# A fused four-layer graph kernel: the result written by four indirect row scatters per step from GpSimd instead of one plain transfer from SyncE

## The edit

SyncE no longer stores. GpSimd gets a new last piece `x_store`: a small tensor operation on 128x4, then four indirect transfers, one for each graph, each of 128 rows of 512 bytes whose row numbers stand in a column of the tile `row_of`. VectorE advances the row numbers by 512 in each step (in float32, then a copy to uint32) ahead of `f1_add`, after the previous step's four scatters have landed.

```diff
-    (4, "f1_lo2_5"), (2, "g1_bias"), (0, "g0_add")]
+    (4, "f1_lo2_5"), (2, "g1_bias"), (0, "g0_add"), (5, "x_store")]
 SP_ORDER = [
-    (0, "x_load"), (0, "g0_adj"), (5, "x_store"), (1, "g1_adj")]
+    (0, "x_load"), (0, "g0_adj"), (1, "g1_adj")]
...
-            def x_store(g):
-                sp.wait_ge(f1["x_ready"], g + 1)
-                sp.dma_start(out_groups[g], x4[:, :, :]).then_inc(x_out, 16)
...
+            nc.gpsimd.iota(row_of_f32[:, :], pattern=[[N, GB]], base=-GB * N, channel_multiplier=1,
+                           allow_small_or_imprecise_dtypes=True).then_inc(row_base_ready, 1)
...
+            def x_store(g):
+                pool.wait_ge(f1["x_ready"], g + 1)
+                pool.wait_ge(row_of_ready, g + 1)
+                earlier(pool, row_seen_done, g)
+                nc.gpsimd.tensor_tensor(row_seen[:, :], eps_sb[:, :], minus_half[:, :], ALU.mult)\
+                    .then_inc(row_seen_done, 1)
+                for b in range(GB):
+                    nc.gpsimd.indirect_dma_start(
+                        out=out_rows, out_offset=bass.IndirectOffsetOnAxis(ap=row_of[:, b:b + 1], axis=0),
+                        in_=x4[:, b, :], in_offset=None).then_inc(x_out, 16)
...
             def f1_tail(g):
+                if isinstance(g, int) and g == 0:
+                    dve.wait_ge(row_base_ready, 1)
+                else:
+                    dve.wait_ge(x_out, 16 * GB * g)
+                V.tensor_scalar(row_of_f32[:, :], row_of_f32[:, :], float(GB * N), None, ALU.add)\
+                    .then_inc(row_step_done, 1)
+                dve.wait_ge(row_step_done, g + 1)
+                V.tensor_copy(row_of[:, :], row_of_f32[:, :]).then_inc(row_of_ready, 1)
                 dve.wait_ge(f1["sum_flipped"], g + 1)
                 dve.wait_ge(x3_held_ready, g + 1)
                 if not isinstance(g, int) or g >= 1:
-                    dve.wait_ge(x_out, 16 * g)
+                    dve.wait_ge(x_out, 16 * GB * g)
                 V.tensor_tensor(flat(x4), flat(x3_held), gate_bank[:, :], ALU.add).then_inc(f1["x_ready"], 1)
```

More of the change, by code:

```diff
@@ L254, in four_layer_kernel @@
                 "sum_ready", "sum_flipped", "x_ready")})
+        row_of = sb("row_of", [P, GB], mybir.dt.uint32)
+        row_of_f32 = sb("row_of_f32", [P, GB])
+        row_seen = sb("row_seen", [P, GB])
+        row_of_ready = sem("row_of_ready")
+        row_seen_done = sem("row_seen_done")
+        row_base_ready = sem("row_base_ready")
+        row_step_done = sem("row_step_done")
         first_in = sem("first_in")
@@ L286, in four_layer_kernel @@
         adj_groups = adj.rearrange("(g b) n m -> g n b m", b=GB)
-        out_groups = out.rearrange("(g b) n d -> g n b d", b=GB)
+        out_rows = out.rearrange("b n d -> (b n) d")
         def per_graph(tile, b, width=N):
@@ L364, in adj_load @@
                 return piece
-            def x_store(g):
-                sp.wait_ge(f1["x_ready"], g + 1)
-                sp.dma_start(out_groups[g], x4[:, :, :]).then_inc(x_out, 16)
-            pieces = {"x_load": x_load, "g0_adj": adj_load("g0"), "g1_adj": adj_load("g1"),
-                      "x_store": x_store}
+            pieces = {"x_load": x_load, "g0_adj": adj_load("g0"), "g1_adj": adj_load("g1")}
             def load_weights():
@@ L382, in _ @@
             run(sp, SP_ORDER, pieces, [load_weights], after=1)
-            sp.wait_ge(x_out, 16 * GROUPS)
+            sp.wait_ge(x_out, 16 * B)
         @block.gpsimd
         def _(pool):
+            nc.gpsimd.iota(row_of_f32[:, :], pattern=[[N, GB]], base=-GB * N, channel_multiplier=1,
+                           allow_small_or_imprecise_dtypes=True).then_inc(row_base_ready, 1)
             nc.gpsimd.memset(ones16[:, :], 1.0)
@@ L534, in _ @@
                       "f0_hold": hold_x1, "g0_add": add_mixed,
-                      "g1_bias": add_bias, "p1_parts": gate_parts}
+                      "g1_bias": add_bias, "p1_parts": gate_parts, "x_store": x_store}
             for k in ("g0", "p0"):
```

## The computation

```python
x = x + relu(softmax(mask(leaky_relu(src + dst))) @ Wh)        # graph attention
x = x + relu-FFN of the one expert (of 32) with the highest logit
x = x + softmax(mask(leaky_relu(src + dst))) @ hidden + bias   # graph attention
x = x + weighted sum of the best two of six three-matmul experts
return x                                                       # (128, 128, 128) float32
```

## Baseline

| quantity | value |
|---|---|
| measured time, median of 2 | 1577.16 us (1576.54 to 1577.78) |
| span of the profiled execution | 1576.3 us |
| VectorE (DVE) busy | 1412.4 us (90%) |
| TensorE (PE) busy | 1337.2 us (85%) |
| ScalarE (ACT) busy | 1024.8 us (65%) |
| GpSimd (POOL) busy | 936.3 us (59%) |
| store of `x4`, from issue to landing | 2.3 us, 32 times |
| DMA queue of SyncE and ScalarE | 7.8% of 16 engines' span |

### Its profile

How to read it: one execution, slowest core, us unless ns; L and a number is a source line. 1 busy time by engine, 2 the same in 40 slices (tenths; PEclk the granted TensorE clock), 3 DMA queues, 4 the chain that set the end, 5 groups by cost and what they waited for, 6 DMA issues and landing times. The chain is left out here.

```text
span 1576.3 us, 28771 instructions
## 1 busy us (share of the span) xinstructions
PE 1337.2 (85%) x7012; PEld 988.8 (63%) x7012; DVE 1412.4 (90%) x3784; ACT 1024.8 (65%) x2305; POOL 936.3 (59%) x1169
## 2 busy tenths in 40 slices
PE   2678888889888888988888898888888888888876
PEld 1456666666666666766666676666666666666643
DVE  4669999999999999999999999999999999999763
ACT  1246667767666776766677676667767666776654
POOL 3445656666565666656666665666666666665443
PEclk9989999999999999999999999999999999999988
DMA  3100000000000000000000000000000000000000
GB/s 110 34 21 21 28 21 27 14 20 27 27 27 20 27 13 20 27 27 27 20 27 13 20 27 27 27 20 25 15 20 27 27 27 20 15 25 7 15 7 14
DMA packets 72399, 37.72 MB, mean 24 GB/s; under 512 B 3888, under 2 KB 71600, under 8 KB 72368
## 3 DMA queue, kind: packets, MB, share of 16 engines
q1 hardware_dynamic: 71360, 37.04, 7.8%
q10 hardware_dynamic: 1008, 0.33, 0.1%
HBM read 28.97 MB, written 8.39 MB: 24 GB/s over the span
## 5 line engine op out<-in xcount | busy, mean ns | idle before, releaser
L447 POOL TENSOR_TENSOR f_lo<-f_gated,f_hi 128x512 fp32r<-128x512 f32 x192 | 243.9, 1283 | 133.8 <-ACT f_hi L705 133.8
L1115 PE MATMUL hid_bank<-p_hi,w_f_hi 128*128 128x512 f32 x448 | 230.8, 515 | 1.4 <-ACT p_spread L658 1.4
L1046 DVE TENSOR_TENSOR f_lo<-f_relu,f_hi 128x512 fp32r<-128x512 f32 x192 | 213.9, 1114 | 12.3 <-ACT f_hi L694 11.8
L667 ACT ACTIVATE f_hi<-hid_bank 128x512 fp32r<-128x512 f32 x256 | 150.4, 603 | 101.9 <-PE hid_bank L1117 91.2
L1115 PE MATMUL out_bank<-f_hi,w_f_hi 128*128 128x512 f32 x448 | 202.5, 452 | 13.5 <-DVE f_lo L1030 9.4
L716 ACT ACTIVATE f_relu<-hid_bank,b_f 128x512 f32<-128x512 f32 x192 | 131.8, 686 | 88.7 <-PE hid_bank L1117 86.9
L1117 PE MATMUL hid_bank<-p_hi,w_f_lo 128*128 128x512 f32 x448 | 179.2, 400 | 0.0
L1116 PE MATMUL hid_bank<-p_lo,w_f_hi 128*128 128x512 f32 x448 | 178.3, 398 | 0.0
L1117 PE MATMUL out_bank<-f_hi,w_f_lo 128*128 128x512 f32 x448 | 178.3, 398 | 0.0
L1116 PE MATMUL out_bank<-f_lo,w_f_hi 128*128 128x512 f32 x448 | 178.3, 398 | 0.0
L1030 DVE SCALAR_TENSOR_TENSOR f_lo<-hid_bank,f_hi 128x512 fp32r<-128x512 f32 x256 | 172.0, 681 | 4.8 <-ACT f_hi L667 4.7
(11 more groups left out here) (155 smaller groups left out, 3579.1 us busy)
## 6 DMA issues: line engine op xcount, KB each, us to landing
g_adj<-in_adj SPq DMA_DIRECT2D x64, 256.0 KB, 3.0
x<-in_x SPq DMA_DIRECT2D x32, 256.0 KB, 2.8
out_x<-x SPq DMA_DIRECT2D x32, 256.0 KB, 2.3
w_f_raw<-in_f_w SPq DMA_DIRECT2D x3, 384.0 KB, 6.9
w_f_raw<-in_f_w SPq DMA_DIRECT2D x2, 512.0 KB, 6.3
b_f_raw<-in_f_b SPq DMA_DIRECT2D x1, 512.0 KB, 4.4
pick_f<-in_gate_pick SPq DMA_DIRECT2D x1, 384.0 KB, 4.4
g_w_turned<-in_g_w_turned ACTq DMA_DIRECT2D x2, 64.0 KB, 3.8
```

What stands on the lines that cost most here:

```text
L447: nc.gpsimd.tensor_tensor(f1["lo2"][e % 2][:, :], f1["gated"][e % 2][:, :], f1["hi2"][e % 2][:, :].bitcast(F32), ALU.subtract)\
L667: nc.scalar.activation(f0["hi"][c % 3][:, :], f0_bank[c][:, :], ACT.Relu)\
L1046: V.tensor_tensor(f1["lo1"][e % 2][:, :], f1["relu1"][e % 2][:, :], f1["hi1"][e % 2][:, :].bitcast(F32), ALU.subtract)\
L1115: M(bank[:, :], hi[w][:, cols], x_hi[:, :], start=start, stop=False)
```

## Expected

VectorE, 90% busy, was taken to set the 46.1 us step. About 3.2 us per step, 32 times, 103 us, plus some 5 us at the end gave 1685, leaned up to 1690 us; range 1612 to 1800.

## Measured

Change in run time: +4.0%.

The kernel with the change takes 1640.86 us (median of 2 runs, 1640.69 to 1641.03) against 1577.16 us: 63.7 us more, ratio 1.040 (95% interval 1.038 to 1.042).

A forecast was written before the change was run, and what follows sets the result against it.

The forecast's parts named there:

- Main cause: GpSimd's list between `g0_add` and `g1_parts`: new piece exceeds the free 2.56 us by 2.5, delaying `g1_parts`, TensorE, then VectorE.
- Price of a scatter: GpSimd's new piece: 1.2 us for each of four scatters plus a 0.2 us small operation, together 5.0 us.
- the rival in which GpSimd hands a scatter on in 0.6 us or less: GpSimd's piece: all four scatters fit into the gap, only VectorE's 0.5 us per step is left, 1595 us; no separate chance.
- Failed step 1: VectorE's two small row-number operations: 0.15 us each and a wait on itself between them, together 0.5 to 0.7 us.
- leaned up a little for the port that VectorE and GpSimd share: Small operations on VectorE and GpSimd: the shared port moves the 1685 us sum slightly up, to 1690 us.
- Failed step 2: After TensorE's turn and VectorE's copy, which have hardly any slack: a saturated VectorE doesn't win the lost time back.
- the scatters land before VectorE asks for them: Each step: scatters land by 832, VectorE asks at 835.28, so no wait unless a scatter takes over 2 us.
- the only part of the end that the forecast had: Kernel end: the last store goes in four pieces, some 5 us.
- the removal of SyncE's store: SyncE's store costs no compute engine anything, so dropping it gives nothing.

## Afterwards

### Why the prediction was right on the direction and the place, and 1.8 times too high in the size

The measured change is +63.7 us; the forecast was +113 (1690 us), in a range of 1612 to 1800. The kernel is slower because the four scatters hold GpSimd for 5.22 us in each step at a place of its list where only 2.56 us are free. That delay stops TensorE and VectorE and costs, with the fall of TensorE's clock that follows, about 70 us; some 18 us come in the last steps, and a gain of 26 us that the forecast didn't have takes part of it back.

**Main cause: right.** The forecast was that the new piece stands in GpSimd's in-order list where only 2.56 us are free, and that what goes beyond delays the bf16 parts, then TensorE's turn, then VectorE. The piece is 5.22 us long, TensorE waits 2.3 us and VectorE 1.9 to 2.1 us in each step. With the plain store kept and GpSimd merely held for 4.9 us at this place, by idle operations, the kernel took 1632.0 us; with the same four scatters put into four other gaps of the list it took 1562.3 us, and with two of the four scatters left out and two at the old place 1560.6 us. So it is not the scatters that cost, but what of them sticks out of the gap. With the plain store kept and only the two operations on VectorE that advance the row numbers added, the kernel took 1551.6 us; beside that the four scatters at this place cost 89 us, and 79 of these go when they are moved.

**Price of a scatter: right in the number.** The estimate was 1.2 us each, 5.0 us for the piece; the trace has one every 1.26 us and 5.22 us, so the rival in which GpSimd hands a scatter on in 0.6 us or less did not come about. The estimate was borrowed from a 128x512 operation with the reason that a scatter has 128 rows to write out; no run changed the number of rows, so that reason isn't shown and the close match may be luck. The Trainium skill, "DMA: Bandwidth & Descriptors", section "SWDGE vs HWDGE vs iDMA", says that for a DMA issued from GpSimd a program on it computes the descriptors, which dedicated hardware does for the queues of SyncE and ScalarE. The trace agrees in so far as the scatter holds GpSimd for about 1 us, while SyncE's store held no compute engine.

**Failed step 1: the row numbers on VectorE as a cost.** The forecast charged 0.5 to 0.7 us a step, some 20 us, for the two small operations, and leaned up a little for the port that VectorE and GpSimd share. The time of each is right (0.16 and 0.17 us), the two together take 0.30 us up to the start of the sum, and with them alone the kernel is 26 us faster, 0.96 us a step. They make GpSimd 0.3 us later against VectorE, and a subtraction on VectorE that began 0.05 us behind one on GpSimd (1.54 us long) now begins 0.26 us ahead of it (0.69 us). One idle operation of 0.2 us on GpSimd, and nothing else, gave the same 1550 us. The premise that failed is that a VectorE at 90% busy is full of its own work: in this one operation 0.85 us a step of its busy time was waiting for GpSimd. The Trainium skill, "SBUF — State Buffer", section "Who interferes with whom", says that an operation of VectorE with two inputs in SBUF and one of GpSimd that reads SBUF contend for a port, which is an exclusive lock, that the later one blocks until the first is done, and that the order of issue decides. The traces agree: 1.54 us against 0.69 on VectorE when it is second, 1.33 to 1.50 us against 1.04 on GpSimd when that is second.

**Failed step 2: nothing is won back.** The forecast passed the 2.5 us by which it took the piece to be too long (2.66 measured) on in full. With TensorE's clock kept up, by ten filler matmuls in its wait, the steps are 47.15 us, 1.97 over the 45.18 of the row numbers alone; some 0.7 us went into small slack, 0.3 ahead of TensorE's turn and 0.4 ahead of VectorE's copy (waits of 2.33 and 1.92 us for a delay of 2.66). Behind the copy VectorE loses and wins about as much. It waits longer for the scores (28.1 us over the whole kernel with the clock kept up, 16.5 with the row numbers alone), and with GpSimd later two softmax operations change their length: one falls from 65.7 to 42.9 us, the other rises from 47.6 to 58.2. So a saturated VectorE did win time back, which the forecast ruled out.

**Left out 1: TensorE's clock.** The 2.3 us wait is followed, in every second step, and from 1183 to 1333 us in four steps running, by about 3 us at 1.2 GHz, the lower of its two levels. Ten filler matmuls in the wait removed this and 17 us. The Trainium skill, "TensorE: Matmul & The Clock Gate", section "HAM oscillation — how this bites in real kernels", tells of a matmul kernel that loses speed as the wait in each pass of its loop throws the clock back again; this trace agrees in so far as 0.56 is granted after the wait in the long steps.

**Left out 2: the last steps.** In the middle the scatters land before VectorE asks for them, as forecast. In the last steps a trip is shorter and the piece still stands at its end, so the next sum waits for the scatters: 11.2 us in two waits. In the longer one, 8.8 us, all but 1.3 us pass before GpSimd has issued the fourth scatter, so it is the issuing, late in the list, that VectorE waits for, and little of it the landing. The last four steps took 150.0 us, against 137.2 with the row numbers alone, and from the last sum to the end it is 8.1 us instead of 3.4; this 4.7 us is the only part of the end that the forecast had (5 us).

The sum in measured terms: -26 for the order of VectorE and GpSimd; +1.97 us in 27 steps, +53, for the hold; +17 for the clock; +13 in the last four steps and +5 at the end. That is +62, against +63.7 measured. It leaves some 2 us for all else, the removal of SyncE's store among it, which the forecast put at nothing and which no run tested by itself.

That the time fell into the range was in part luck. The two terms left out, 17 us for the clock and 13 for the last steps, make up for part of what was charged too much; without them the kernel would have taken about 1611 us, just under the range.

### What to carry to other kernels

Price work that moves to an engine with an in-order list by the gap at the place where it is put: total idle time (41% here) doesn't help if 5.2 us go where 2.6 are free, and the same work cut into pieces for several gaps cost 11 us instead of 89. On two engines that block each other, look in the timeline for pairs of operations that start within 0.1 us of each other: here 0.2 us of delay on one of them was worth 27 us in all, and a change made for another purpose turned the order round. What an extra wait costs should also be read beside the granted clock.

### What the runs showed that was not expected

- An idle operation of 0.2 us on GpSimd made the kernel 27 us faster (1550.1 against 1577.3 us).
- Idle stretches of TensorE of 2.32 and 2.33 us in the same loop led to a fall of the clock in one step and not in the next. With GpSimd held for 4.9 us by idle operations the stretches were 1.99 us, and only two of them between 200 and 1400 us were followed by a fall. Why one stretch is followed by it and another of the same length isn't stays open.
- Four scatters of 128 rows follow each other at 1.26 us, 0.98 us of it on GpSimd, and the chain that ended last shows 2.24 us from a scatter's start to its landing, 1.28 us from its end.
